# Expert numbers packed three to a table value: one register load a chunk instead of three, split by shifts and masks

## The chip, the cores and the metric

One core of one Trainium2 chip runs the kernel. The metric is the device time of one execution in microseconds (us), the median over several runs. The engines are PE (TensorE: matmuls; PEld is its weight load), DVE (VectorE), ACT (ScalarE), POOL (GpSimd) and SP (SyncE, which only issues transfers). A "q" behind an engine's name marks its instruction queue, which also executes loads of registers and arithmetic on registers.

## What is computed

The input x holds 4 x 1024 tokens of width 128. Cut to its core, the reference is:

```python
x = x + 0.5 * ffn(layernorm(x))
x = x + attn(layernorm(x))        # causal linear attention, 16 heads of 8
x = x + 0.5 * ffn(layernorm(x))   # the same weights again

def ffn(x):
    shared = gelu(x @ ws1 + bs1) @ ws2 + bs2
    aff = softmax(x @ Wr + br)              # 31 experts
    vals, idx = top_k(aff, 3)
    routed = sum over the 3 chosen experts e of vals_e * (gelu(x @ We1[e] + Be1[e]) @ We2[e] + Be2[e])
    return shared + routed + x
```

All weights are float32, and each expert is a 128 x 128 and a 128 x 128 matrix.

## The kernel before

The 4096 tokens are 32 tiles of 128, in two groups of 16 tiles. Each of the two feed-forward layers does both groups, so there are four expert runs: 0 and 1 in the first layer, 2 and 3 in the second. Around them stand routing, the shared expert and the attention.

**Routing (`route`, L1147 on the vector engine).** Every token gets three slots in a DRAM buffer that is sorted by expert, where every expert's slots are padded to whole tiles of 128. There are 78 slot tiles. The vector engine computes the expert number of each slot tile (L1177), a matmul with the identity turns this column into a row (L804 and on), and L1192 copies the row as 128 int32 values a group into `expert_tab` in SBUF. POOL then scatters each token's row to its slots, 48 indirect transfers for each group (L455).

**Expert runs (`run_experts`).** 78 slot tiles are 26 chunks of three tiles. For each chunk SP loads 192 KB of sorted rows (L386), PE transposes them (L876), the vector engine copies the transposes out of PSUM into `xsT` (L1244) and copies the three experts' weights (128 x 257 each) from the resident table `experts` into a ring (L1238). PE does the first product (L896), ACT the GELU (L635), PE the second product (L883), ACT copies the result (L521) and stores it (L621). The weight copy takes its source address from a register that holds the expert number. The numbers come into registers by `expert_ids_of` (L1226 to L1233): the load at L1230 brings 6 values ahead of chunk 0, 3 ahead of chunk 1, and then 12 values ahead of every fourth chunk (9 the last time). So a run has eight loads: 6, 3, five times 12, and 9 values. Each is one instruction of the vector engine's queue, and the program order puts it between the `xsT` copy of one chunk and the weight copies of the next. At each weight copy the queue also computes the address from the register (at L1238 as well).

`chunk_steps` (L262) runs most of the chunks in a loop of four chunks on every engine. In run 1, the vector engine has extra work in the last 16 chunks (L1261 and on): additions of gathered results into x, and the normalization of the first tokens of the attention.

**Order on POOL.** POOL works through one fixed list: constants, scatter of run 0, scatter of run 1, gather of run 0's results (48 indirect transfers, L468), then the outer products of the attention (L479), among which the gather of run 1 and the scatter of run 2 are spread; after the attention the rest of scatter 2, scatter 3, gather 2, gather 3. The gather of a run waits until all chunks of this run are stored. SP starts to load the chunks of a run when its scatter has landed. The attention starts when run 1 is stored, since it uses the buffers of the runs again.

The change touches `expert_tab`'s declaration, the constants on POOL (L413 to L444), the matmul that turns the column of expert numbers into a row, L1192, and `expert_ids_of`.

Of the kernel before, what the change touches and what calls it, by code (L numbers as in the profile page):

```python
# [13 lines left out]
P = 128  # L14
# [6 lines left out]
def macaron_kernel(nc, x_in, qkv_w, qkv_b, out_w, out_b, ws1, bs1, ws2, bs2,  # L21
# [32 lines left out]
    RING = 4  # L54
    RP = 32
    W_COLS = 2 * F + 1
    assert D == P and F == P and SLOT_TILES % CH == 0 and (CHUNKS - 2) % RING == 0
    HEAD_CUTS = [(0, 6), (6, 11), (11, 16)]
    CUTS = len(HEAD_CUTS)
# [13 lines left out]
    with ExitStack() as ctx:  # L73
        def sb(name, shape, dt=F32):
            return ctx.enter_context(nc.sbuf_tensor(name, shape, dt))
# [68 lines left out]
        slots = sb("slots", [P, TILES, TOPK], U32)  # L144
        ended = sb("ended", [P, E])
        tile_expert = sb("tile_expert", [P, 1])
        expert_tab = sb("expert_tab", [1, GROUPS * P], I32)
        y_tok = sb("y_tok", [P, TILES, TOPK, D])


# [261 lines left out]
        def _(pool):  # L412
# [4 lines left out]
            def link(ins):  # L417
# [11 lines left out]
            pool.memset(v_aug[:], 1.0)  # L429
            pool.memset(gates[:], 1.0)  # L430
            pool.iota(expert_ids[:], [[1, E]], base=0, channel_multiplier=0, allow_small_or_imprecise_dtypes=True)
            link(pool.iota(row_id[:], [[1, 1]], base=0, channel_multiplier=1, allow_small_or_imprecise_dtypes=True))
            pool.affine_select(out=ident[:], in_=ident[:], compare_op=ALU.not_equal, fill=1.0, base=0,
                               pattern=[[-1, P]], channel_multiplier=1)
# [3 lines left out]
            pool.affine_select(out=before[:], in_=before[:], compare_op=ALU.is_ge, fill=0.0, base=-1,  # L438
                               pattern=[[1, P]], channel_multiplier=-1)

            link(pool.affine_select(out=head_mask[:], in_=head_mask[:], compare_op=ALU.is_ge, fill=0.0, base=0,
                                    pattern=[[-HD, HEADS], [0, HA]], channel_multiplier=1))
            pool.affine_select(out=head_mask[:], in_=head_mask[:], compare_op=ALU.is_ge, fill=0.0, base=HD - 1,
# [268 lines left out]
        def _(pe):  # L712
# [44 lines left out]
            def route(q):  # L757
# [43 lines left out]
                for s in range(1, GT):  # L801
# [2 lines left out]
                                    start=False, stop=s == GT - 1, skip_group_check=True)  # L804
                ins.then_inc(ranks_done, 1)
                pe.wait_ge(tile_expert_ready, q + 1)
                pe.matmul(bank[6][0:1, P:2 * P], tile_expert[:], ident[:], start=True, stop=True
                          ).then_inc(expert_row_done, 1)

            def shared_h(q, j):  # L810
# [186 lines left out]
        def _(dve):  # L997
# [149 lines left out]
            def route(q):  # L1147
# [3 lines left out]
                def link(ins):  # L1151
                    link_filled(q, ins)
# [36 lines left out]
                    link(dve.tensor_reduce(slot_f[:, a:b, :], hot_slots[:, a:b, :, :], AXX, ALU.add))  # L1189
                    dve.tensor_copy(slots[:, first + a:first + b, :], slot_f[:, a:b, :]).then_inc(slots_ready, 1)  # L1190
                dve.wait_ge(expert_row_done, q + 1)
                link(dve.tensor_copy(expert_tab[0:1, g * P:g * P + P], bank[6][0:1, P:2 * P]))  # L1192

            def shared(q):

# [26 lines left out]
            def run_experts(q):  # L1222

                g = q % GROUPS

                def expert_ids_of(c, n, i):  # L1226

                    at = g * P + c * CH
                    at = slice(at, at + n * CH) if isinstance(i, int) else bass.ds(i * (RING * CH) + at, n * CH)
                    _, ids = nc.values_load_multi_w_load_instructions(  # L1230
                        expert_tab[0:1, at], engines=(mybir.EngineType.DVE,), min_val=0, max_val=E - 1,
                        skip_runtime_bounds_check_because="the table's values are capped at E - 1")
                    return {c + k: ids[k * CH:(k + 1) * CH] for k in range(n)}  # L1233

                def weights(C, i):
                    wait_chunks(dve, y_done, C - RING + 1, i)
                    for u, e in enumerate(ids[C - q * CHUNKS]):
                        ins = dve.tensor_copy(w_ring[:, C % RING, u:u + 1, :], experts[:, bass.ds(e, 1), :])  # L1238
                    ins.then_inc(weights_copied, 1)

                def turned(C, i):
                    wait_chunks(dve, xs_transposed, C + 1, i)
                    wait_chunks(dve, h_done, C - 1, i)
                    dve.tensor_copy(xsT[:, C % 2, :], bank[C % 2][:, 0:CH * P]).then_inc(xsT_ready, 1)  # L1244

                ids = {}

                def step(C, i, head, tail):

                    c = C - q * CHUNKS  # L1250
                    if c < 2 or (c - 2) % RING == 0:
                        a, b = (0, 2) if c == 0 else (2, 3) if c == 1 else (c + 1, min(c + 1 + RING, CHUNKS))
                        ids.update(expert_ids_of(a, b - a, i))
                    if head:
                        weights(C, i)
                        turned(C, i)
                    if not tail:
                        weights(C + 1, i)
                        turned(C + 1, i)
                    k = c - (CHUNKS - 4 * RING)  # L1260
                    if q == 1 and 0 <= k < 2 * TOPK:  # L1261
                        if k % 2 == 0 and k:
                            dve.wait_ge(dve_step, quad_step[0])
                        quad_step[0] = mark(add_choice(0, 0, k // 2, (2 * (k % 2), 2 * (k % 2) + 1)))
                    elif q == 1 and k >= 2 * TOPK:
                        k -= 2 * TOPK
                        for k in (TOPK,) if k == 0 else range(TOPK - 1 + 2 * k, TOPK + 1 + 2 * k):
                            if k < QUAD_STAGES:
                                quad_stage(0, 0, k)

                if q == 0:
                    dve.wait_ge(experts_loaded, 16 * N_EXPERT_W)
                chunk_steps(dve, q, step)
# [170 lines left out]
```

## Time and profile before

| | us |
|---|---|
| median of the runs | 734.48 |
| lowest and highest of 3 runs | 730.66, 740.83 |
| span of the profiled execution, first to last instruction | 725.1 |

The profile lists no further time for the profiled execution than its span; the median of the runs lies 9.4 us above it, for what lies around the span.

| | PE | PEld | DVE | ACT | POOL |
|---|---|---|---|---|---|
| busy, us | 496.4 | 388.3 | 480.0 | 248.0 | 486.2 |
| share of the span | 68% | 54% | 66% | 34% | 67% |

Register loads and register arithmetic are in the trace, but they don't count as busy. No engine is busy throughout, so the order of time has to be read from the chain that ended last and from the waits of the stages. The runs stand at about 105 to 170 us (run 0), 170 to 237 (run 1), 523 to 586 (run 2) and 587 to 648 (run 3).

### The profile page before, as it was taken

Reading aid. Unit: us, or ns where it says so; the run is one execution under the profiler, and the core shown is the slowest. Engines: PE = TensorE matmul, PEld = TensorE weight load, DVE = VectorE, ACT = ScalarE, POOL = GpSimd, SP = SyncE. Lnnn points to the kernel's source line nnn. Section 1 sums busy time; section 2 is a strip of 40 time slices with the busy share of each in tenths; the row PEclk is TensorE's granted clock in tenths of the full one; section 3 lists DMA queues with packets and bytes.
Section 4 is the critical chain, followed back from the end, with each engine's and each line's share of the span. In section 5 each row is a group of like instructions: output and inputs, shape, how many; then the busy total and the mean of one; then the engine's idle time right before and its main releaser. Section 6 shows DMA issues by size and latency. Waiting matters only on the chain.

```text
span 725.1 us, 10888 instructions
## 1 busy us (share of the span) xinstructions
PE 496.4 (68%) x2877; PEld 388.3 (54%) x2877; DVE 480.0 (66%) x1598; ACT 248.0 (34%) x713; POOL 486.2 (67%) x461
## 2 busy tenths in 40 slices
PE   3938618777787788887866888886376787789200
PEld 3636418777687345454643554555266776777200
DVE  6885805357466497999988878997743565442762
ACT  3323005455454332222322222333045555463000
POOL 2077877772777666664778566587777727777774
PEclk9966758899999797887757878995599999999755
DMA  6997136767875100000120000001377678862342
GB/s 193 304 314 220 42 104 198 208 193 199 214 207 156 41 2 14 23 22 15 42 52 11 0 16 22 23 30 52 95 203 216 191 203 218 219 160 52 85 104 62
DMA packets 125869, 85.59 MB, mean 118 GB/s; under 512 B 10270, under 2 KB 117186, under 8 KB 125826
## 3 DMA queue, kind: packets, MB, share of 16 engines
q1 hardware_dynamic: 71938, 39.45, 19.0%
q0 software_dynamic: 12288, 25.19, 12.8%
q10 hardware_dynamic: 41600, 20.45, 10.3%
q8 instruction: 18, 0.29, 0.2%
q14 instruction: 25, 0.20, 0.1%
HBM read 39.70 MB, written 45.35 MB: 117 GB/s over the span
## 4 chain that ended last, share of the span: by engine, by line
PE 32%; DVE 22%; POOL 18%; DVEq 12%; issue 11%; DMA 3%; ACT 2%; POOLq 0%; SPq 0%; ACTq 0%
POOL y_tok L468 10%; DVEq L1230 10%; POOL xs_rows L455 7%; PE bank L896 7%; PE bank L918 6%; PE bank L883 5%; PE bank L876 3%; DVE num_den L1363 3%; DVE xsT L1244 2%; PE bank L733 2%; DVE hot_slots L1358 2%; DVE w_ring L1238 1%; PE bank L960 1%; DVE x L1278 1%; DVE quad_a L1026 1%
## 5 line engine op out<-in xcount | busy, mean ns | idle before, releaser
L455 POOL DMA_INDIRECT xs_rows<-xn,slots x192 | 193.3, 1007 | 86.3 <-issue 56.3
L468 POOL DMA_INDIRECT y_tok<-ys_rows,slots x192 | 190.7, 993 | 79.7 <-issue 54.7
L635 ACT ACTIVATE hT<-bank,w_ring 128x128 f32<-128x128 f32 x312 | 92.0, 366 | 157.6 <-PE bank L896 156.9
L1238 DVE COPY w_ring<-experts 128x257 f32 x312 | 77.5, 302 | 93.0 <-issue 73.2
L896 PE MATMUL bank<-xsT,w_ring 128*128 128x128 f32 x624 | 95.8, 293 | 56.7 <-DVE xsT L1244 56.7
L896 PEld LDWEIGHTS bank<-xsT,w_ring 128*128 128x128 f32 x624 | 83.8, 204 | 63.5 <-DVE xsT L1244 63.3
L479 POOL TENSOR_TENSOR w_ring<-qk,v_aug 128x1152 f32<-128x1152 f32 x32 | 70.4, 2199 | 62.9 <-ACT qk L554 62.8
L883 PE MATMUL bank<-w_ring,hT 128*128 128x128 f32 x624 | 91.3, 284 | 1.2 <-ACT hT L635 1.2
L918 PE MATMUL bank<-w_ring,tri 128*128 128x360 f32 (+1 forms) x192 | 83.2, 578 | 4.3 <-POOL w_ring L479 3.3
L1244 DVE COPY xsT<-bank 128x384 f32<-128x384 f32 x104 | 57.3, 551 | 41.3 <-PE bank L876 41.0
L883 PEld LDWEIGHTS bank<-w_ring,hT 128*128 128x128 f32 x624 | 82.0, 200 | 2.2 <-ACT hT L635 2.0
L876 PE MATMUL bank<-ident,xs_in 128*128 128x128 f32 x312 | 54.4, 288 | 27.7 <-DMA xs_in<-xs_rows 27.7
L1358 DVE TENSOR_TENSOR hot_slots<-bank,qk 128x360 f32<-128x360 f32 (+1 forms) x96 | 50.3, 550 | 26.3 <-PE bank L918 25.5
L521 ACT ACTIVATE ys_out<-bank 128x384 f32<-128x384 f32 (+1 forms) x112 | 56.6, 505 | 9.4 <-PE bank L883 5.1
L918 PEld LDWEIGHTS bank<-w_ring,tri 128*128 128x128 f32 x192 | 40.9, 228 | 30.5 <-issue 20.6
L876 PEld LDWEIGHTS bank<-ident,xs_in 128*128 128x128 f32 x312 | 40.3, 151 | 28.8 <-issue 27.9
L1278 DVE SCALAR_TENSOR_TENSOR x<-y_tok,half_gate,x 128x128 f32<-128x128 f32 x144 | 45.3, 371 | 15.2 <-DMA y_tok<-ys_rows,slots 14.3
L1363 DVE TENSOR_REDUCE num_den<-hot_slots 128x144 f32<-128x1152 f32 x32 | 43.2, 1349 | 0.5
L521 ACT ACTIVATE q_oT<-bank 128x256 f32<-128x256 f32 (+1 forms) x34 | 12.6, 372 | 87.3 <-PE bank L944 82.8
L753 PE MATMUL bank<-ident,xn 128*128 128x128 f32 x80 | 17.3, 381 | 26.1 <-DVE xn L1069 21.8
L733 PE MATMUL bank<-attn_wT,ys_out 128*128 128x384 f32 x64 | 33.0, 603 | 2.6 <-ACT ys_out L521 1.9
L928 PEld LDWEIGHTS bank<-v_aug,qk 128*128 128x128 f32 x64 | 13.4, 217 | 32.4 <-DVE state L1381 24.9
(154 smaller groups left out, 759.3 us busy)
## 6 DMA issues: line engine op xcount, KB each, us to landing
xs_in<-xs_rows SPq DMA_DIRECT2D x104, 192.0 KB
ys_rows<-ys_out ACTq DMA_DIRECT2D x104, 192.0 KB
xs_rows<-ys_out SPq DMA_DIRECT2D x2, 4992.0 KB, 26.2
xs_rows<-xn,slots POOLq DMA_INDIRECT x192
y_tok<-ys_rows,slots POOLq DMA_INDIRECT x192, 2.6
out_dram<-x SPq DMA_DIRECT2D x7, 256.0 KB, 2.4
x<-in_L_attn_x_dram SPq DMA_DIRECT2D x2, 512.0 KB, 4.6
out_dram<-x SPq DMA_DIRECT2D x4, 64.0 KB, 1.6
```

What stands on the lines that cost most here:

```text
L455: pool.indirect_dma_start(xs_rows[g], bass.IndirectOffsetOnAxis(slots[:, n, k:k + 1], 0), xn[:, n, :], None).then_inc(xs_scattered[g], 16)
L468: pool.indirect_dma_start(y_tok[:, g * GT + t, k, :], None, ys_rows[g], bass.IndirectOffsetOnAxis(slots[:, g * GT + t, k:k + 1], 0)).then_ ...
L479: pool.tensor_tensor(kv[:, n % 2, :, :, :], k.unsqueeze(2).broadcast_to([P, HEADS, HA, HD]), v_aug[:, n % 2, :, :].unsqueeze(3).broadcast_ ...
L521: return act.activation(dst, src, ACT.Copy)
L635: ins = act.activation(hT[:, C % 2, u * P:(u + 1) * P], bank[2 + C % 2][:, u * P:(u + 1) * P], ACT.Gelu, bias=w_ring[:, C % RING, u, 2 * F ...
L876: ins = pe.transpose(bank[C % 2][:, u * P:(u + 1) * P], xs_in[:, r, u, :], ident[:])
L883: ins = pe.matmul(bank[4 + C % 2][:, u * P:(u + 1) * P], hT[:, C % 2, u * P:(u + 1) * P], w_ring[:, C % RING, u, F:2 * F], start=True, sto ...
L896: ins = pe.matmul(bank[2 + C % 2][:, u * P:(u + 1) * P], w_ring[:, C % RING, u, 0:F], xsT[:, C % 2, u * P:(u + 1) * P], start=True, stop=True)
L918: pe.matmul(bank[2 + c][:, 0:(b - a) * HA * HD], tri[:], kv[:, n % 2, a:b, :, :].rearrange("p h e d -> p (h e d)"), start=True, stop=True) ...
L1230: _, ids = nc.values_load_multi_w_load_instructions(expert_tab[0:1, at], engines=(mybir.EngineType.DVE,), min_val=0, max_val=E - 1, skip_r ...
L1238: ins = dve.tensor_copy(w_ring[:, C % RING, u:u + 1, :], experts[:, bass.ds(e, 1), :])
L1244: dve.tensor_copy(xsT[:, C % 2, :], bank[C % 2][:, 0:CH * P]).then_inc(xsT_ready, 1)
```

## The change

A value of the table now holds the three expert numbers of one chunk, five bits each: e0 + 32 e1 + 1024 e2. The matmul that turned the column of numbers into a row by the identity now takes a constant matrix `pack` of 128 x 26 in which column c has 1, 32 and 1024 in rows 3c, 3c+1 and 3c+2; POOL makes it among its constants. The table shrinks to 26 values a group. A load brings 2, 1, five times 4, and 3 values instead of 6, 3, five times 12, and 9. Each weight copy takes its expert number out of the loaded register by a shift and a mask.

```diff
+    ID_BITS = 5
...
-        expert_tab = sb("expert_tab", [1, GROUPS * P], I32)
+        pack = sb("pack", [P, CHUNKS])
+        expert_tab = sb("expert_tab", [1, GROUPS * CHUNKS], I32)
...
+            pool.memset(pack[:], 0.0)
...
+            for u in range(CH - 1):
+                link(pool.affine_select(out=pack[:], in_=pack[:], compare_op=ALU.not_equal,
+                                        fill=float(2 ** (ID_BITS * u)), base=-u, pattern=[[-CH, CHUNKS]],
+                                        channel_multiplier=1))
+            pool.affine_select(out=pack[:], in_=pack[:], compare_op=ALU.not_equal,
+                               fill=float(2 ** (ID_BITS * (CH - 1))), base=1 - CH, pattern=[[-CH, CHUNKS]],
+                               channel_multiplier=1)
...
-                pe.matmul(bank[6][0:1, P:2 * P], tile_expert[:], ident[:], start=True, stop=True
+                pe.matmul(bank[6][0:1, P:P + CHUNKS], tile_expert[:], pack[:], start=True, stop=True
                           ).then_inc(expert_row_done, 1)
...
-                link(dve.tensor_copy(expert_tab[0:1, g * P:g * P + P], bank[6][0:1, P:2 * P]))
+                link(dve.tensor_copy(expert_tab[0:1, g * CHUNKS:(g + 1) * CHUNKS], bank[6][0:1, P:P + CHUNKS]))
...
-                    at = g * P + c * CH
-                    at = slice(at, at + n * CH) if isinstance(i, int) else bass.ds(i * (RING * CH) + at, n * CH)
-                    _, ids = nc.values_load_multi_w_load_instructions(
-                        expert_tab[0:1, at], engines=(mybir.EngineType.DVE,), min_val=0, max_val=E - 1,
-                        skip_runtime_bounds_check_because="the table's values are capped at E - 1")
-                    return {c + k: ids[k * CH:(k + 1) * CH] for k in range(n)}
+                    at = g * CHUNKS + c
+                    at = slice(at, at + n) if isinstance(i, int) else bass.ds(i * RING + at, n)
+                    _, packed = nc.values_load_multi_w_load_instructions(
+                        expert_tab[0:1, at], engines=(mybir.EngineType.DVE,), min_val=0,
+                        max_val=2 ** (ID_BITS * CH) - 1,
+                        skip_runtime_bounds_check_because="each of the CH numbers in a value is at most E - 1")
+                    return {c + k: [((v >> (ID_BITS * u)) & (2 ** ID_BITS - 1)).with_bounds(min_val=0, max_val=E - 1)
+                                    for u in range(CH)] for k, v in enumerate(packed)}
```

## Rows read from the trace of the kernel before

**Rows 1.** The chain that ended last: shares of the span by line.

```profile
POOL y_tok L468 10%; DVEq L1230 10%; POOL xs_rows L455 7%; PE bank L896 7%; PE bank L918 6%; PE bank L883 5%; PE bank L876 3%; DVE num_den L1363 3%; DVE xsT L1244 2%; PE bank L733 2%; DVE hot_slots L1358 2%; DVE w_ring L1238 1%; PE bank L960 1%; DVE x L1278 1%; DVE quad_a L1026 1%
```

**Rows 2.** Chain in order of time (start, us, what), one stall of run 0.

```profile
150.69 4.38 DVEq L1230
...
156.53 0.94 PE bank L896 x6
```

**Rows 3.** Waits of PE's weight loads: us in total, times, longest.

```profile
PEld bank L896 <- DVE xsT L1244: 63.3, 27, 4.1
```

**Rows 4.** L1230: ns min/median/max; values a load: 12, 12, 9, 3, 3.

```profile
L1230 DVEq TENSOR_LOAD <-expert_tab x5: 2733/3921/4295, 174.6 to 214.8; - x5
L1230 DVEq TENSOR_LOAD <-expert_tab x5: 3077/4425/5015, 527.5 to 567.1; - x5
L1230 DVEq TENSOR_LOAD <-expert_tab x1: 2951/2951/2951, 160.3 to 160.3; - x1
L1230 DVEq TENSOR_LOAD <-expert_tab x1: 745/745/745, 172.7 to 172.7; - x1
L1230 DVEq TENSOR_LOAD <-expert_tab x1: 1379/1379/1379, 588.1 to 588.1; - x1
```

**Rows 5.** Windows, runs 0-3: stretch, length, busy PE/PEld/DVE/ACT/POOL, clock, DMA share, GB/s.

```profile
110.57:160.34 49.77, 37.87 (x302) 36.68 (x301) 23.94 (x80) 25.43 (x80) 37.89 (x40) 0.93 0.70 198
174.58:226.08 51.50, 39.96 (x307) 38.67 (x306) 29.29 (x112) 26.05 (x83) 39.03 (x40) 0.90 0.72 195
527.50:576.48 48.98, 34.64 (x302) 33.45 (x302) 23.86 (x81) 25.33 (x81) 37.40 (x39) 1.00 0.71 201
590.19:637.54 47.35, 35.82 (x297) 34.50 (x296) 24.55 (x82) 25.07 (x80) 34.60 (x36) 0.96 0.77 204
```

**Rows 6.** Timeline of PE in run 0: first products of neighbouring chunks.

```profile
159.97 0.83 PE L896 MATMUL bank<-xsT,w_ring 128*128 128x128 f32 x6
...
161.64 0.83 PE L896 MATMUL bank<-xsT,w_ring 128*128 128x128 f32 x6
```

**Rows 7.** Timeline of POOL: ends of scatters, starts of gathers, first outer product.

```profile
162.25 0.96 POOL L455 DMA_INDIRECT xs_rows<-xn,slots  x1 [0.30 <-issue]
175.17 0.98 POOL L468 DMA_INDIRECT y_tok<-ys_rows,slots  x1 [11.96 <-DMA ys_rows<-ys_out]
...
236.16 0.94 POOL L468 DMA_INDIRECT y_tok<-ys_rows,slots  x1 [0.30 <-issue]
243.72 2.17 POOL L479 TENSOR_TENSOR w_ring<-qk,v_aug 128x1152 f32<-128x1152 f32 x1 [6.62 <-ACT qk L554]
...
579.74 0.96 POOL L455 DMA_INDIRECT xs_rows<-xn,slots  x1 [0.30 <-issue]
592.27 0.97 POOL L468 DMA_INDIRECT y_tok<-ys_rows,slots  x1 [11.57 <-DMA ys_rows<-ys_out]
...
655.05 0.94 POOL L468 DMA_INDIRECT y_tok<-ys_rows,slots  x1 [0.30 <-issue]
```

**Rows 8.** Queue instructions on registers at the weight copies: ns min/median/max.

```profile
L1238 DVEq FUSED_REGOPS  x312: 57/57/65, 89.6 to 641.6; - x156
```

**Rows 9.** First PE work of the kernel (timeline).

```profile
10.73 1.94 PE L753 MATMUL bank<-ident,xn 128*128 128x128 f32 x8 [10.73 <-DVE xn L1069]
```

**Rows 10.** Timeline of POOL: the constants' last instruction.

```profile
5.20 0.45 POOL L443 TENSOR_SCALAR_AFFINE_SELECT head_mask<-head_mask 128x144 f32<-128x144 f32 x1
```

**Rows 11.** Timeline, start of run 1: SP's first loads, PE's first transposes.

```profile
164.84 7.20 SPq L386 DMA_DIRECT2D xs_in<-xs_rows  x6
...
170.35 0.82 PE L876 MATMUL bank<-ident,xs_in 128*128 128x128 f32 x6
```

**Rows 12.** Chain: first chunk's load of run 0, last store of run 3.

```profile
103.69 3.42 DMA xs_in<-xs_rows
...
648.11 2.92 DMA ys_rows<-ys_out
```

**Rows 13.** The page's 40 slices of the span: GB/s moved by DMA.

```profile
GB/s 193 304 314 220 42 104 198 208 193 199 214 207 156 41 2 14 23 22 15 42 52 11 0 16 22 23 30 52 95 203 216 191 203 218 219 160 52 85 104 62
```

## The prediction

> **What bounds the kernel now.** I read the engines' busy shares first: no engine is above 68%, so busy time doesn't tell the bound. The chain that ended last does, by stage. POOL's transfers and the register load L1230 are its largest lines, 10% each; 10% of 725.1 us is some 73 us [rows 1]. Next I read the chain in order of time inside an expert run. A load of twelve values holds the vector engine's queue for 4.38 us; only then can the weight copies and the `xsT` copy be issued, and PE's first product behind them starts at 156.53 [rows 2]. The waits say the same in sum: PE's weight loads at L896 stood 63.3 us behind `xsT`, 27 times, on average 2.34 us [rows 3]. Between stalls PE takes 161.64 - 159.97 = 1.67 us a chunk, 6.68 us for four chunks [rows 6], where the windows show 49.77 / 5 = 9.95, 10.30, 9.80 and 9.47 us for four chunks in runs 0 to 3 [rows 5]. So in the runs the load, and behind it PE, is the bound.
>
> Around the runs POOL is. It sits idle 11.96 us between scatter 1 and gather 0, and 11.57 us between scatter 3 and gather 2, each time until a run is stored; the other rows follow each other at 0.30 us [rows 7]. What the runs give back beyond these two gaps meets POOL's own list. That is the heart of the sum.
>
> **The load.** Twenty loads fall from twelve values to four, four from nine to three, and those of six and three ahead of a run to two and one. Twelve values take 2.73 to 5.02 us, with medians of 3.92 and 4.43 in two runs; nine took 2.95 once; three took 0.75 at the least and 1.38 at the most [rows 4]. Four values are bounded by the shortest load of three, 0.75, and by a third of the longest of twelve, 5.02 / 3 = 1.67. I take a third of the lower median, 1.3 us, which is also near the longest load of three. Some 2.6 to 3.1 us a group of four chunks then leave the queue, and the late thing is PE's own pace or the vector engine's work.
>
> The Trainium skill puts a bulk load of registers at some 200 ns a register (Runtime: NRT & Kernel Launch, "Instruction fetch mechanics"). Twelve would take 2.4 us by it and four an estimated 0.8. The trace's median of 3.92 us is 327 ns a value, so it disagrees in size [rows 4]; with the page's price the sum would come out as in the rival "no stall left" below.
>
> **Shifts and masks.** Each of the 312 weight copies has one fused register instruction of 57 ns now [rows 8]. Shift and mask should be one more such pair. Below, it costs nothing: the queue issues ahead while the copy before still executes. Above, two unfused steps of 57 ns with as much again between them, 0.2 us a copy, 2.4 us a group. I take 0.07 us a copy, near the row's 57 ns: 0.9 us a group. Register pressure is no reason for more, as fewer values are held.
>
> **A group of four chunks after.** The vector engine is busy 23.94 / 5 = 4.8 us a group in run 0 [rows 5]. With 1.3 of load and 0.9 of register work it is 7.0; PE wants 6.68 [rows 6]. The two nearly tie and disturb each other, so I take 7.2. In run 1 the extra additions make 29.29 / 5 = 5.9 us of busy time, and 8.1 in all. Five groups save 49.77 - 36 = 13.8 us in run 0, 51.50 - 40.5 = 11.0 in run 1, 13.0 in run 2 and 47.35 - 36 = 11.3 in run 3. The nine-value load behind them shortens by two thirds of 2.95 = 2.0, of which I count 1.2, since the stalls are shorter than the loads [rows 3, 4]. The loads of six and three lie beside the wait for a run's first rows: nothing.
>
> **What of it reaches the end, first layer.** Run 0 would be stored 15 us earlier than 175.17, at 160.2; but scatter 1 ends at 162.25 + 0.96, so POOL starts gather 0 at 163.5 and ends 236.16 + 0.94 - 11.7 = 225.4 [rows 7]. Run 1 can't start before scatter 1 has landed: SP issued its first load at 164.84 already [rows 11], with 3.42 us to land as in run 0 [rows 12], 168.3; PE began at 170.35 [rows 11]. I count 1.5 us for this. So the end of run 1, and the first outer product of the attention behind it, move by 1.5 + 11.0 + 1.2 = 13.7 us, from 243.72 to 230.0. POOL is free at 225.4, 4.6 us sooner, so all of the 13.7 us counts. The attention itself and the second routing only shift.
>
> **Second layer.** Measured in the old times, run 2 would be stored at 592.27 - 13.0 - 1.2 = 578.1, but POOL issues scatter 3 until 580.70. Gather 2 starts at 581.0 instead of 592.27: 11.3 us. Gather 3 began at 655.05 right behind gather 2 [rows 7], while run 3's last store landed at 648.11 + 2.92 = 651.03 [rows 12]; at 643.8 it needs run 3 by then, and this is stored near 651.0 - 12.5 = 638.5. So the tail moves by POOL's gap alone, 11.3 us, and 1 to 3 us of runs 2 and 3 go unused.
>
> **The small parts.** `pack` costs POOL one fill and three selects. Each is bounded by the 0.45 us of the head mask's select, so below 2 us with their links; POOL's constants end at 5.65 [rows 10], and PE's first work waits for the vector engine until 10.73 [rows 9]: hidden, and if it were not, 2 us. The matmul and the copy of the row shrink from 128 to 26 columns, once a routing. I count nothing, between a loss of 0 and a gain of 0.3 us each.
>
> **Sum.** 13.7 + 11.3 = 25.0 us: the span falls from 725.1 to 700.1. The page gives no time of the profiled execution beyond its span; the median of the runs is 9.4 us above it, and I carry this over: 734.5 - 25.0 = 709.5.
>
> **Rivals.** *No stall left.* If loads of four take 0.8 us and the register work hides, a group takes PE's 6.7 us, in run 1 some 7.2. The attention starts 1.5 + 15.5 + 1.2 = 18.2 us earlier, where POOL stops it at 243.72 - 225.4 = 18.3; the tail stays at 11.3. Time 705. For it: the shortest load of three took 0.75 [rows 4]. Against: per value, the loads of nine and twelve in the middle of a run cost more. More than 29.6 us can't be gained, as POOL's list has no other gap in these stages.
>
> *A load's time is that of the traffic, not of its count.* Twelve values took from 2.73 to 5.02 us, a spread as large as the third hoped for, and three took 0.75 or 1.38 [rows 4]. If four need 2.3 us, a group takes 8.1 (run 1: 9.1). Run 1 gives 1.5 + 6.0 + 0.8 = 8.3, run 2 8.5 + 0.8 = 9.3 of the gap: 17.6 in all, 717. The Trainium skill has a floor of some 600 ns for such a load (DMA: Bandwidth & Descriptors, "Latency and other measured facts"). The 0.75 us for three agrees with a floor; no load of one or two stands in this trace.
>
> *Transfers become the bound.* Four chunks move 4 x 384 KB in and out; at 7.2 us, with POOL's 64 KB every 1.26 us, this is about 270 GB/s, where 204 GB/s show a DMA share of 0.77, so 265 at a share of 1 [rows 5]. Against: slices of 304 and 314 GB/s [rows 13]. At 250 GB/s a group takes 7.9: 8.5 + 9.5 + 1.5 = 19.5 us saved, 715.
>
> *Slower: the split is dear.* The queue does the shifts and masks one by one at the copies, with their moves, each behind the one before. It decides from the point where load, copies and split exceed the old group: 1.3 + 4.8 + 12x = 9.8, x = 0.31 us a copy. At 0.4 us a group takes 10.9, runs 0 to 3 each last some 5 us longer, and gathers and attention wait for two of them in a row in both layers: 20 us, 754. For it: 312 copies on the engine that is the bound. Against: the address work of today is 57 ns.
>
> **Chances.** Forecast 0.58 (705 to 714), no stall left 0.16, load stays long 0.13, transfers 0.07, slower 0.06. The range: below, the 705 less 4 us for the spread of the runs (730.66 to 740.83); above, past 717 towards the case with both costly ends, load 1.67 and split 0.2: a group of 8.9 (run 1: 10.0), some 10 us saved, 724. Both ends together are unlikely, so I stop at 722. So 700 to 722; outside lie the slower case and tails. A measurement tells about 2% from no change: 719.8. Faster 0.83, same 0.11, slower 0.06.
>
> **What would show it.** Loads of four near 1.3 us; PE's waits behind `xsT` at L896 down from 63 us to under 15; groups of 7.2 us; both of POOL's gaps gone, with the tail then a row of gathers at 0.30 us; one more register instruction a copy. Wrong if loads stay above 2 us, if PE waits for `xs_in` in the middle of a run, or if one of POOL's gaps remains.

## The result and the profile after

| | before | after |
|---|---|---|
| median of the runs, us | 732.57 | 695.77 |
| lowest and highest (4 runs each), us | 727.37, 740.83 | 691.68, 699.18 |
| span of the profiled execution, us | 725.1 | 692.6 |

The medians lie 36.8 us apart. The ratio is 0.954, with an interval of 0.949 to 0.959: faster, by some 34 us of 732.57. Ratios, and the time of e1 below, leave out executions that took over 1.5% longer than the fastest of the same kernel, as the 740.83 did. The forecast was 709.5 us with a range of 700 to 722. So the sign was right, and the time lies 13.7 us below the forecast and below the range.

I read the page first, the busy shares and the chain that ended last. The register load L1240 (L1230 before) has fallen from 10% of the chain to 2%, and POOL's two lists of transfers have grown from 17% to 21% [rows 1].

```profile
PE 488.1 (70%) x2877; PEld 382.2 (55%) x2877; DVE 494.4 (71%) x1598; ACT 246.8 (36%) x713; POOL 485.8 (70%) x465
...
POOL y_tok L478 13%; POOL xs_rows L465 8%; PE bank L906 6%; PE bank L928 5%; PE bank L893 4%; DVE num_den L1375 3%; DVE hot_slots L1370 3%; PE bank L886 3%; DVEq L1240 2%; PE bank L743 2%; DVE x L1290 2%; DVE xsT L1256 1%; PE bank L970 1%; PE bank L812 1%; DVE top_id L1147 1%
```

Next the loads of four values in runs 0 to 3 (ns min/median/max). They take some 1.5 us, against 3.92 and 4.43 us for twelve [rows 4].

```profile
L1240 DVEq TENSOR_LOAD <-expert_tab x5: 1085/1448/1726, 109.7 to 139.4; - x5
L1240 DVEq TENSOR_LOAD <-expert_tab x5: 977/1648/1732, 171.7 to 201.9; - x5
L1240 DVEq TENSOR_LOAD <-expert_tab x5: 1000/1545/1818, 507.4 to 537.2; - x5
L1240 DVEq TENSOR_LOAD <-expert_tab x5: 975/1406/1755, 568.6 to 597.8; - x5
```

PE's weight loads at L906 wait 14.6 us behind `xsT` where they waited 63.3 [rows 3].

```profile
PEld bank L906 <- DVE xsT L1256: 14.6, 22, 1.8
```

The windows of runs 0 to 3 (columns as in rows 5) are 36 to 38 us long where they were 47 to 52. Divided by five, a group of four chunks takes 7.32, 7.69, 7.38 and 7.28 us. The mean granted clock of PE is 0.98 to 1.00 in all four, where it was 0.90 to 1.00 [rows 5].

```profile
109.71:146.33 36.62, 35.16 (x304) 34.24 (x304) 26.00 (x81) 25.39 (x81) 28.03 (x29) 0.98 0.91 256
171.66:210.12 38.46, 36.08 (x313) 35.06 (x313) 30.92 (x111) 25.94 (x84) 29.61 (x30) 0.99 0.91 253
507.37:544.27 36.90, 34.51 (x302) 33.50 (x302) 26.11 (x81) 25.44 (x81) 28.06 (x30) 1.00 0.89 253
568.64:605.03 36.39, 34.21 (x300) 33.23 (x300) 25.20 (x80) 25.17 (x80) 27.55 (x30) 1.00 0.91 253
```

Last, POOL's timeline at the two places where it used to wait [rows 7]. Scatter 1 ends at 163.70 and gather 0 begins at 164.00; scatter 3 ends at 560.06 and gather 2 begins at 560.36. Both gaps are down to the usual 0.30 us, and POOL comes to the first outer product 0.63 us before its input is there.

```profile
162.74 0.96 POOL L465 DMA_INDIRECT xs_rows<-xn,slots  x1 [0.30 <-issue]
164.00 0.98 POOL L478 DMA_INDIRECT y_tok<-ys_rows,slots  x1 [0.30 <-issue]
...
224.63 0.94 POOL L478 DMA_INDIRECT y_tok<-ys_rows,slots  x1 [0.30 <-issue]
226.20 2.17 POOL L489 TENSOR_TENSOR w_ring<-qk,v_aug 128x1152 f32<-128x1152 f32 x1 [0.63 <-ACT qk L564]
...
559.10 0.96 POOL L465 DMA_INDIRECT xs_rows<-xn,slots  x1 [0.30 <-issue]
560.36 0.97 POOL L478 DMA_INDIRECT y_tok<-ys_rows,slots  x1 [0.30 <-issue]
```

These rows and rows 7 cut the span into four stretches, in us. The third column is a second profile of the kernel before (experiment e9 below).

| stretch | before | before, again | after | before less after | forecast |
|---|---|---|---|---|---|
| start to the first outer product | 243.72 | 243.37 | 226.20 | 17.5 | 13.7 |
| from there to the end of scatter 3 | 336.98 | 330.98 | 333.86 | 3.1 | 0 |
| POOL's gap ahead of gather 2 | 11.57 | 16.72 | 0.30 | 11.3 | 11.3 |
| gather 2 to the end | 132.83 | 134.03 | 132.24 | 0.6 | 0 |
| span | 725.1 | 725.1 | 692.6 | 32.5 | 25.0 |

### The profile page after: what moved, and what is told of

Same layout as the page of the kernel before. It is cut to its first block, busy times and chain, and to the rows that moved or that the text cites. A ratio compares the mean times of both kernels' runs of the same rounds, so it can differ in the third digit from the quotient of the medians.

```text
span 692.6 us, 11415 instructions
## 1 busy us (share of the span) xinstructions
PE 488.1 (70%) x2877; PEld 382.2 (55%) x2877; DVE 494.4 (71%) x1598; ACT 246.8 (36%) x713; POOL 485.8 (70%) x465
## 3 DMA queue, kind: packets, MB, share of 16 engines
q10 hardware_dynamic: 41600, 20.45, 10.5%
## 4 chain that ended last, share of the span: by engine, by line
PE 29%; DVE 27%; POOL 22%; issue 12%; DVEq 3%; DMA 3%; ACT 2%; POOLq 0%; ACTq 0%
POOL y_tok L478 13%; POOL xs_rows L465 8%; PE bank L906 6%; PE bank L928 5%; PE bank L893 4%; DVE num_den L1375 3%; DVE hot_slots L1370 3%; PE bank L886 3%; DVEq L1240 2%; PE bank L743 2%; DVE x L1290 2%; DVE xsT L1256 1%; PE bank L970 1%; PE bank L812 1%; DVE top_id L1147 1%
## 5 line engine op out<-in xcount | busy, mean ns | idle before, releaser
L1250 DVE COPY w_ring<-experts 128x257 f32 x312 | 87.6, 323 | 38.2 <-issue 22.5
L906 PE MATMUL bank<-xsT,w_ring 128*128 128x128 f32 x624 | 93.4, 288 | 8.8 <-DVE xsT L1256 8.7
L906 PEld LDWEIGHTS bank<-xsT,w_ring 128*128 128x128 f32 x624 | 81.8, 200 | 14.9 <-DVE xsT L1256 14.6
L893 PE MATMUL bank<-w_ring,hT 128*128 128x128 f32 x624 | 87.2, 276 | 1.2 <-ACT hT L645 1.2
L893 PEld LDWEIGHTS bank<-w_ring,hT 128*128 128x128 f32 x624 | 78.1, 192 | 2.0 <-ACT hT L645 2.0
```

Source lines behind the costliest of these rows:

```text
L893: ins = pe.matmul(bank[4 + C % 2][:, u * P:(u + 1) * P], hT[:, C % 2, u * P:(u + 1) * P], w_ring[:, C % RING, u, F:2 * F], start=True, sto ...
L906: ins = pe.matmul(bank[2 + C % 2][:, u * P:(u + 1) * P], w_ring[:, C % RING, u, 0:F], xsT[:, C % 2, u * P:(u + 1) * P], start=True, stop=True)
```

## The experiments

The theory after the result: a load of twelve holds the queue so long that PE runs dry; loads of four don't; and then POOL's list sets the end. Open was how much belongs to the load's size, how much to the split, whether packing is needed at all, whether POOL really is the next bound, and why more came out than the "29.6 us" that I had called the most. The medians of the kernel before beside the three groups of runs were 730.13 (e1 to e4), 732.05 (e5 to e8) and 732.23 (e9 to e11).

### The size of a load: e1, e10, e8

e1 is the packed kernel, but a load brings three times as many registers, of which the first are used; e10 brings twice as many. So that these loads stay inside it, the table has 64 values, zero where nothing stands (as in e7 and e8).

```diff
-                    at = slice(at, at + n) if isinstance(i, int) else bass.ds(i * RING + at, n)
+                    at = slice(at, at + 3 * n) if isinstance(i, int) else bass.ds(i * RING + at, 3 * n)   # e10: 2 * n
...
-                                    for u in range(CH)] for k, v in enumerate(packed)}
+                                    for u in range(CH)] for k, v in enumerate(packed[:n])}
```

e8 is e1 without the split; it leaves out the shifts and masks, so that all three tiles of a chunk use the first tile's expert number.

```diff
-                    return {c + k: [((v >> (ID_BITS * u)) & (2 ** ID_BITS - 1)).with_bounds(min_val=0, max_val=E - 1)
-                                    for u in range(CH)] for k, v in enumerate(packed)}
+                    return {c + k: [v] * CH for k, v in enumerate(packed[:n])}
```

> The packed kernel, but each load brings three times as many table values as it uses (6, 3, 12 and 9 again, the others unused). Theory (the gain is the shorter load alone): loads of twelve take 3.5 to 4.5 us again, a group of four chunks takes 10 to 10.5 us, POOL's gap ahead of gather 2 is back at 11 us or more, and the time is that of the kernel before or up to 1.5% above it (ratio 1.00 to 1.015), since the shifts stay. Rival (the small table, the packed matmul or the fewer live registers bring part of it): ratio 0.97 or less.

> The packed kernel, but each load brings twice as many table values as it uses (8 where the packed kernel brings 4 and the one above 12). Theory (the length of one load decides, by what PE's pace doesn't cover): loads of 2.5 to 3.0 us, a group of 8.6 to 9.4 us, a mean clock in the runs below that of the packed kernel's 0.98 to 1.00, POOL's gap ahead of gather 2 back at 3 to 8 us; time 712 to 728. Rival (a step: stalls of this length cost nothing or all of it): below 700 or above 740.

> The packed kernel with loads of twelve registers (as in the kernel with long loads above, which took 750) and without the shifts and masks: only the first expert number of a chunk is in the table and all three tiles of the chunk use it. Theory (the split added its time behind each long load, and PE came back from the longer stalls at a lower granted clock): groups near 9.9 us, mean granted clock in the runs 0.9 or more, time 726 to 736. Rival (the long unused loads cost by themselves, with the pad in the table or the registers): time 744 or more.

e1's four runs took 741.15, 747.77, 752.29 and 752.43 us. The first two give 744.5, 1.02 of the 729.4 us that the kernel before took beside them by the same rule, where I had expected 1.015 at the most. Two runs give no interval, but the lowest of the four lies above the highest of the kernel before, 734.11. The groups are longer than expected too, 10.8 to 11.6 us and not 10 to 10.5. e10 measured 712.04, ratio 0.978 [0.965, 0.992], the low end of what I expected, with groups of 8.6 to 9.5 us (8.6 to 9.4 expected). e8 measured 732.18, ratio 1.004 [0.999, 1.009], the time of the kernel before. e10's loads of eight in run 0, and the gap that it leaves POOL ahead of gather 2, where I had expected 3 to 8 us:

```profile
L1240 DVEq TENSOR_LOAD <-expert_tab x5: 2004/2958/3419, 110.0 to 146.4; - x5
...
577.12 0.97 POOL L478 DMA_INDIRECT y_tok<-ys_rows,slots  x1 [8.92 <-DMA ys_rows<-ys_out]
```

e1's runs 0 and 2, and how PE comes back from two stalls in run 2:

```profile
109.66:167.33 57.67, 43.31 (x305) 42.12 (x304) 25.89 (x82) 25.93 (x81) 40.26 (x42) 0.82 0.63 178
534.21:592.31 58.10, 42.57 (x302) 41.37 (x302) 24.92 (x81) 26.15 (x81) 40.73 (x42) 0.85 0.62 178
...
551.27 1.65 PE L906 MATMUL bank<-xsT,w_ring 128*128 128x128 f32 x6 [3.38 <-DVE xsT L1256]
552.71 1.49 PE L893 MATMUL bank<-w_ring,hT 128*128 128x128 f32 x6
...
554.40 0.83 PE L906 MATMUL bank<-xsT,w_ring 128*128 128x128 f32 x6
...
563.06 0.94 PE L906 MATMUL bank<-xsT,w_ring 128*128 128x128 f32 x6 [3.50 <-DVE xsT L1256]
```

With everything else packed, the time goes with the number of registers in a load: four 695.8, eight 712.0, twelve 744.5 us, and POOL's gap ahead of gather 2 with it: 0.30, 8.92 and 19.24 us. That settles the load as the cause. The rows of e1 show a second cost that my sum didn't have. After 3.38 us without work PE's first product takes 1.65 us instead of 0.83, twice as long: the granted clock from 551.27 to 552.71 is 0.50, which is 1.2 GHz instead of 2.4. The next product is slow too; from 554.40 to 556.00 the clock is 1.00, and a product takes 0.83 again. Not every stall has this price: behind 3.50 us without work, in the same run, the first product takes 0.94. Over the window of run 0 the granted clock is 0.82, and PE is busy 43.31 us for 305 matmuls where the packed kernel needs 35.16 for 304.

e8's runs had clocks of 0.82 to 0.93 and groups of 9.9 to 11.7 us; I had expected 9.9 and a clock of 0.9 or more. So the time came out as expected, but not from the groups that I had worked it out from. Beside e1 it says that with loads of twelve the split costs some 12 us (744.5 - 732.18), or 9.7 by the two spans, 746.0 and 736.3; neither figure has an interval.

### Fewer values, or only shorter holds: e4, e2, e11

e4 is the kernel before, unpacked, with one load of three values ahead of every chunk instead of twelve ahead of every fourth. e2 is the same edit in the packed kernel: one value ahead of every chunk. e11 is e2 with `MOVES = 3` instead of 2, the number of POOL's transfers that follow each outer product of the attention.

```diff
-                    if c < 2 or (c - 2) % RING == 0:
-                        a, b = (0, 2) if c == 0 else (2, 3) if c == 1 else (c + 1, min(c + 1 + RING, CHUNKS))
+                    if c + 1 < CHUNKS:
+                        a, b = (0, 2) if c == 0 else (c + 1, c + 2)
...
-        MOVES = 2
+        MOVES = 3   # e11 alone
```

> The kernel before, unpacked, with one load of three values ahead of each chunk instead of twelve every fourth. The summed time of the loads stays near 98 us if a value costs about 0.3 us in any load. Theory (what counts is how long the vector engine's queue is held at one time against the slack that PE leaves, and the sum against PE's pace): loads of 0.75 to 1.1 us, a group of 8.4 to 9.0 us instead of 9.9, time 8 to 14 us below the kernel before (ratio 0.98 to 0.99). Rival (only the number of values counts): ratio 1.00. Other rival (only the longest single stall counts, below 1.2 us all hidden): ratio 0.955.

> The packed kernel with one load of one value ahead of each chunk instead of four values every fourth chunk. Loads should take 0.3 to 0.45 us and fit beside PE's work, so that a group takes 6.8 to 7.0 us instead of 7.3. Theory (POOL's list is now the bound around the runs): the end moves by less than 1.5 us against the changed kernel, ratio to the kernel before 0.950 to 0.956. Rival (the length of the expert runs still sets the end): runs 1 and 2 are 2 us shorter each and the end moves by 3 to 5 us, ratio 0.947 or less.

> One packed value ahead of each chunk, and POOL issues three instead of two of its indirect transfers behind each outer product of the attention from the sixth on, so that 11 fewer of gather 1 and of scatter 2 are left for the stretch behind the attention. Theory (POOL's list bounds that stretch, but scatter 3 also waits for its slots, which came only 3 us ahead of it): 1 to 4 us less than the kernel with one value a chunk, ratio 0.945 to 0.952. Rival (the attention's outer products come later by the third transfer): no gain or a loss, ratio 0.955 or more.

e4 measured 700.74 us, ratio 0.963 [0.952, 0.973]. I had expected 0.98 to 0.99, so this theory missed, and the rival with 0.955 was near: most of the gain comes without any packing. All its loads together take longer than before's, 100 of about 1.04 us, some 104 us against 98.0, yet a group takes 7.48 to 8.12 us. Its loads, its PE waits, run 0, and the vector engine around one load:

```profile
L1230 DVEq TENSOR_LOAD <-expert_tab x100: 742/1035/1583, 89.5 to 614.0; - x100
...
PEld bank L896 <- DVE xsT L1244: 17.5, 38, 1.3
...
112.07:149.45 37.38, 36.49 (x310) 34.81 (x310) 24.41 (x80) 25.69 (x82) 28.47 (x29) 0.99 0.92 254
...
L1230 DVEq TENSOR_LOAD <-expert_tab x1: 997/997/997, 132.3 to 132.3; - x1
...
132.55 0.55 DVE L1244 COPY xsT<-bank 128x384 f32<-128x384 f32 x1
133.46 0.70 DVE L1238 COPY w_ring<-experts 128x257 f32 x3 [0.36 <-issue]
```

The load runs from 132.3 to 133.3, and the `xsT` copy from 132.55 to 133.10, inside it. The engine still has work that was issued before, so a load of 1.0 us costs 0.36 us of idle time. In the kernel before, the load of 4.38 us that starts at 150.69 [rows 2] leaves the engine idle for 4.46 us:

```profile
155.31 0.70 DVE L1238 COPY w_ring<-experts 128x257 f32 x3 [4.46 <-issue]
```

There PE waits 2.3 us on average and 4.1 at the longest [rows 3], in e4 1.3 at the longest. The price is the length of one hold, not the sum of all loads.

e2 measured 695.70 us, ratio 0.957 [0.947, 0.968], the same as packed. Its loads, its run 0, and POOL at the first outer product:

```profile
L1240 DVEq TENSOR_LOAD <-expert_tab x100: 301/313/1031, 86.9 to 603.7; - x100
...
109.44:143.55 34.11, 34.11 (x304) 34.11 (x304) 27.76 (x81) 25.57 (x81) 25.93 (x27) 0.99 0.92 266
...
223.33 0.94 POOL L478 DMA_INDIRECT y_tok<-ys_rows,slots  x1 [0.30 <-issue]
225.37 2.17 POOL L489 TENSOR_TENSOR w_ring<-qk,v_aug 128x1152 f32<-128x1152 f32 x1 [1.09 <-ACT qk L564]
```

PE is busy for the whole window, 34.11 of 34.11 us, 6.82 us a group, and runs 0 to 3 are shorter than the packed kernel's by 2.5, 1.3, 2.8 and 2.3 us. The time doesn't move: gather 2 starts 0.30 us behind scatter 3 in both. e11 measured 699.57 us, ratio 0.960 [0.948, 0.972]: no gain, where I had expected 1 to 4 us less than e2. The rows that it takes out of POOL's list behind the attention lengthen the attention instead: from the first to the last outer product of its second half it takes 107.5 us where e2 takes 96.5. POOL then waits 12.45 us for slots, and gather 2 starts at 567.57 where e2's starts at 558.70.

### The price of the split: e3, e7

e3 is the packed kernel without the split: as in e8 it leaves out the shifts and masks, and the three tiles use the first tile's expert number. e7 adds four more register steps to each of the 312 weight copies, an "or" with registers that hold zero and are loaded once a run.

```diff
+                def dear(e):
+                    for z in zeros_of_table:
+                        e = e | z
+                    return e.with_bounds(min_val=0, max_val=E - 1)
```

> Leaves out the shifts and masks: the table holds only the first expert number of a chunk and all three tiles of the chunk use it. Same number of loads and copies as the changed kernel. Theory: the split costs 0.04 us for each of the 520 register steps, a good part of it hidden, so a group shortens by 0.2 to 0.6 us and, with POOL as the bound, the end moves by less than 1.5 us (ratio 0.950 to 0.956). Rival (the split is a noticeable loss): the end moves by 4 us or more, ratio under 0.949.

> The packed kernel with four more register steps for each weight copy (an OR with a register that holds zero). Theory: in the 12 copies of a group these steps of 0.045 us are exposed, 2.0 to 2.4 us a group, so a group takes 9.2 to 9.8 us and POOL's gap ahead of gather 2 comes back by about 5 us; time 707 to 716. Rival (the queue hides them behind the copies): time below 699. Other rival (each step costs 0.1 us or more with its gap): time above 725.

e3 measured 694.54 us, ratio 0.955 [0.945, 0.965]: with loads of four the split costs nothing that can be measured, though groups take 6.90 to 7.30 us without it. e7 measured 727.35, ratio 0.997 [0.993, 1.001]. Its groups of 9.50 to 10.00 us came near the 9.2 to 9.8 that I had expected; the time did not, since I had expected 707 to 716. Three weight copies in a row in the kernel before and in the packed kernel, two of e7, and e7's gap ahead of gather 2:

```profile
209.94 0.69 DVE L1238 COPY w_ring<-experts 128x257 f32 x3
...
127.69 0.88 DVE L1250 COPY w_ring<-experts 128x257 f32 x3
...
547.65 0.29 DVE L1254 COPY w_ring<-experts 128x257 f32 x1 [0.30 <-issue]
548.24 0.30 DVE L1254 COPY w_ring<-experts 128x257 f32 x1 [0.30 <-issue]
...
595.88 0.97 POOL L478 DMA_INDIRECT y_tok<-ys_rows,slots  x1 [11.36 <-DMA ys_rows<-ys_out]
```

The copies follow each other at 0.59 us, against a median of 0.28 in the packed kernel and 0.21 before: four steps cost 0.31 us a copy, about 0.08 each. With groups as long as before's, POOL's gap is back at 11.36 us, and the time is before's. So the rival "slower: the split is dear" had its turning point about right (0.31 us a copy by its working, 0.31 + 0.07 = 0.38 measured at equal time); the split that was built stays far below it.

### Is POOL the bound? e5, e6

Three more indirect gathers, into a buffer that nothing reads, stand ahead of gather 0 and ahead of gather 2: in the packed kernel (e5) and in the kernel before (e6). Like the gathers, they wait until the run is stored.

```diff
+                if row == 0 and q % 2 == 0:
...
+                    for r in range(3):
+                        pool.indirect_dma_start(spare[:, r, :], None, ys_rows[g],
+                                                bass.IndirectOffsetOnAxis(slots[:, g * GT + r, 0:1], 0)
+                                                ).then_inc(spare_done, 16)
```

> The packed kernel with three more indirect gathers on POOL, into a spare buffer, ahead of gather 0 and again ahead of gather 2: 3 x 1.26 = 3.8 us of POOL time in each place. Theory (POOL's list bounds both places after the change): the first outer product of the attention comes 3.0 to 3.8 us later and gather 3 ends 3.8 us later still, so the span grows by 6.5 to 8 us, time 701 to 705. Rival (the expert runs still bound): growth below 2 us.

> The kernel before with the same two times three more gathers on POOL. Theory: they fall into POOL's gaps of 12 us ahead of gather 0 and gather 2 in part only, as these gaps end when the run is stored and the gathers wait for that too; so gather 2 and 3 end 3.8 us later, while the attention, which waited 6.6 us for run 1, starts when it did. The time grows by 2.5 to 5 us, about half of what the packed kernel shows, ratio 1.003 to 1.007. Rival (POOL bounds both places in the kernel before as well): growth of 6.5 us or more.

e5 measured 701.53 us, ratio 0.961 [0.952, 0.970]; e6 measured 732.82, ratio 1.003 [0.998, 1.007]. In e5's trace the stretch from the end of scatter 1 to the first outer product grows from 62.5 to 66.1 us, and that from scatter 3 to gather 2 from 0.3 to 4.1, 7.4 us in all; the medians differ by 5.8. POOL's rows in e5, at the first outer product and ahead of gather 2:

```profile
228.91 0.94 POOL L487 DMA_INDIRECT y_tok<-ys_rows,slots  x1 [0.30 <-issue]
229.87 2.19 POOL L498 TENSOR_TENSOR w_ring<-qk,v_aug 128x1152 f32<-128x1152 f32 x1
...
565.99 0.98 POOL L480 DMA_INDIRECT spare<-ys_rows,slots  x1 [0.30 <-issue]
569.79 0.95 POOL L487 DMA_INDIRECT y_tok<-ys_rows,slots  x1 [0.30 <-issue]
```

The outer product now waits for nothing but POOL itself, and three rows push gather 2 by three rows, 3.8 us. So POOL's list bounds the packed kernel at these two places.

e6 doesn't show that the kernel before is free of this bound. The six rows cost it 0.8 us by the medians, less than I had expected (2.5 to 5), but the interval of the ratio runs from a gain of 1 us to a loss of 5. In its trace the rows come behind a wait for the run's stores and push gather 2 by 3.88 us:

```profile
597.08 0.97 POOL L470 DMA_INDIRECT spare<-ys_rows,slots  x1 [15.53 <-DMA ys_rows<-ys_out]
...
600.96 0.94 POOL L477 DMA_INDIRECT y_tok<-ys_rows,slots  x1 [0.30 <-issue]
```

From there to the end it takes 132.9 us, as in the kernel before (132.8 and 134.0), and its first outer product at 246.21 waits for POOL alone. So from gather 2 on POOL's list sets the end of either kernel. What the change takes away is the time in which POOL stands idle ahead of it: 15.53 us in e6, 0.3 in the packed kernel.

### The kernel before once more: e9

This is the kernel before, unchanged.

> The kernel before once more, unchanged, for a second profile. Theory (behind its long stalls PE comes back at a granted clock that differs from execution to execution, and the first profile was one of the quicker ones): windows of five 12-value loads between 47 and 56 us, the longer ones at the lower mean clock (0.82 to 0.88), the shorter ones at 0.93 to 1.00; POOL's gap ahead of gather 2 between 11 and 18 us; span 722 to 735. Rival (the first profile is typical and the extra gain of the packed kernel lies elsewhere): windows within 1 us of 49.8, 51.5, 49.0 and 47.4 and a gap of 11 to 12 us.

e9 measured 726.88 us with a span of 725.1, the same as the first profile, but it is put together in another way (the third column of the table above). Runs 2 and 3 of e9, POOL ahead of gather 2, and how PE comes back from a stall of run 2 in e9 and in the first profile:

```profile
521.37:576.58 55.21, 41.48 (x302) 40.30 (x302) 24.20 (x81) 25.74 (x81) 40.48 (x42) 0.85 0.65 184
589.96:639.01 49.05, 37.47 (x297) 36.12 (x296) 25.26 (x82) 25.11 (x80) 36.58 (x38) 0.93 0.73 203
...
591.07 0.97 POOL L468 DMA_INDIRECT y_tok<-ys_rows,slots  x1 [16.72 <-DMA ys_rows<-ys_out]
...
536.22 1.65 PE L896 MATMUL bank<-xsT,w_ring 128*128 128x128 f32 x6 [3.56 <-DVE xsT L1244]
...
542.60 0.94 PE L896 MATMUL bank<-xsT,w_ring 128*128 128x128 f32 x6 [3.58 <-DVE xsT L1244]
```

Run 2 takes 55.21 us at a clock of 0.85, where the first profile had 48.98 at 1.00 [rows 5]: the same code, with 6.8 us more busy time of PE for the same 302 matmuls. The stalls of the two windows are alike: ahead of L896 PE waits 1.26, 3.56, 3.78, 2.60 and 2.52 us in e9, and 1.50, 3.58, 3.02, 3.55 and 2.69 in the first profile. But behind 3.56 us the first product takes 1.65 us in e9, and behind 3.58 us it takes 0.94 in the first profile. Which stalls are followed by the lower clock, no run shows. POOL's gap, read as 11.57 us before the prediction [rows 7], is 16.72 here. The spans agree all the same, since run 2's window begins 6.1 us sooner in e9 and lasts 6.2 us longer.

## Why the prediction missed

Its mechanism held: loads of four near 1.3 us (1.5 measured), PE's waits under 15 us (14.6), groups of 7.2 us (7.32, 7.38, 7.28 outside run 1), both of POOL's gaps gone, transfers no bound (a DMA share of 0.89 to 0.91 at 253 to 256 GB/s). The register work is as dear as taken: the weight copies, at 0.21 us before, follow each other at 0.28, which is the 0.07 us a copy of the forecast. Only its form differs, as shift and mask are not one fused instruction but 520 plain ones of 45 ns. POOL's gap in the second layer went as forecast, 11.3 us against 11.27, in the profile from which it had been read. Of the 13.7 us by which the forecast missed, 7.5 lie in the spans (32.5 - 25.0: 3.8 in the first layer, 3.1 between the first outer product and scatter 3, 0.6 in the tail), 4.3 in the distance from span to median, and 1.9 in the kernel before, whose median came down from 734.48 to 732.57 with a fourth run. These terms missed:

**The first layer, 13.7 forecast, 17.5 measured.** The five groups of run 1 gave 13.0 us instead of 11.0, since a group takes 7.69 us and not 8.1. I had added the load and the register work to the vector engine's busy time, as if none lay beside the other; the load in e4 shows a whole copy inside it. The clock has a part in the 13.0: PE is busy 36.08 us in this window where it was busy 39.96 [rows 5]. The start of run 1 gave 2.75 us instead of 1.5: PE began at 167.60, 2.6 us after SP's first load of that run at 165.00, where I had taken 3.42 to land, and my own working, from 170.35 to 168.3, had been 2.05 before I rounded it down. The end of the run gave 1.55 instead of 1.2, and the last 0.2 lie between PE's start and the first load of four.

```profile
165.00 4.69 SPq L388 DMA_DIRECT2D xs_in<-xs_rows  x6
...
167.60 1.52 PE L886 MATMUL bank<-ident,xs_in 128*128 128x128 f32 x6 [12.34 <-issue]
```

**"The attention itself and the second routing only shift."** The stretch from the first outer product to scatter 3 was 3.1 us shorter. But it is 337.0 and 331.0 us in the two profiles of the kernel before, and the packed kernel's 333.9 lies between. No run shows that the change shortens it.

**"More than 29.6 us can't be gained."** The 29.6 was the sum of 18.3 and 11.3 us, both from the gaps of one execution. The second gap is 11.57, 16.72 and, with e6's spare rows behind it, 15.53 us in three profiles of the unpacked kernel. POOL's list was the right thing to look at; its slack is not one number. From the first outer product to gather 2 the two profiles of the kernel before take 348.6 and 347.7 us and the packed kernel 334.2, so this layer gave 13.5 to 14.4 us by them: the 11.3 was too small as a gain, and its match with the one gap is luck. The rival "no stall left" (18.2 us in the first layer) came nearest there.

**"9.4 us above it, and I carry this over."** Every run lasts some 1.8 us longer than its span (694.37 and 692.6, 726.88 and 725.1). The other 7.6 us of my 9.4 were no cost around the span: the profiled execution was one of the quicker ones of a kernel whose runs spread over 13 us. Against 732.57 that execution is 5.7 us quick (725.1 + 1.8), the one after is 1.4 us quick (694.37 against 695.77). So the medians differ by 4.3 us more than the spans do: 32.5 + 4.3 = 36.8. This part is the least certain: without the 740.83 the median of the kernel before is 730.66, and the 4.3 are 2.4.

Beside this stands a cost that I had left out: behind some of PE's stalls the work runs at the lower clock. Loads of twelve give windows with a clock anywhere from 0.82 to 1.00, and with it runs of 47 to 58 us; loads of eight give 0.91 to 1.00, and loads of four and less 0.97 to 1.00 in the windows above and in those of e3 (e7, whose dear split makes PE wait again, 0.92 to 1.00). Where a median execution of the kernel before loses the 4.3 us was not seen, as both of its profiles fell on quick ones; e6, with a span of 733.9 and clocks of 0.82 to 0.96, is the nearest. Why the split costs some 10 to 12 us with loads of twelve and nothing with loads of four also stays open; that the clock does it fits e1's 0.82 to 0.86 against e8's 0.82 to 0.93, but the two were not separated.

**The load's price.** The rival by which a load's time is that of the traffic falls: medians of 0.31, 1.04, 1.45, 2.96 and 4.11 us for one, three, four, eight and twelve values (e2, e4, and run 0 of after, e10 and e1) go with the count. What spreads the loads of one count, 2.73 to 5.02 us for twelve [rows 4], no run shows. The Trainium skill gives such a load a floor of some 600 ns (DMA: Bandwidth & Descriptors, "Latency and other measured facts"); e2's loads of one value took 0.301 us at the least and 0.313 in the median, so the measurement is below the floor and decides. The Trainium skill's 200 ns a register, given there with a view to the register loads that the runtime adds (Runtime: NRT & Kernel Launch, "Instruction fetch mechanics"), is less than any row here shows: 313 to 412 ns a value by the medians.

No version was faster than the packed kernel: e2 and e3 lie within its spread, and what is left between the runs is POOL's list.

## What to carry to other kernels

An in-order queue pays for the length of one hold, not for the sum: look for the longest instruction that stands in it, cut it so that the work already issued covers it, and only then think about making it cheaper (e4 got 29 us with more load time than before, where e2 got 34 beside the same runs). Before a gap in one trace becomes a cap on the gain, read it in more than one execution, and take the time around the span from runs that show both. What remains then is the next engine's fixed list. Three spare rows tell whether that list is the bound where it doesn't stand idle ahead of them, as in e5; behind an open wait, as in e6, they push what follows in any case.

## What the runs showed of the hardware

- A register load holds the vector engine's queue but not the engine: an `xsT` copy of 0.55 us ran wholly inside a load of 1.0 us, which left 0.36 us idle (e4).
- A load costs 0.31 us for one value and, by the medians, 0.33 to 0.41 us for each of three to twelve, nearly in proportion.
- Shift and mask are plain register instructions of 45 ns beside the fused one of 57 ns; exposed, a step costs about 0.08 us (e7).

```profile
L1250 DVEq ALU_OP  x520: 40/45/57, 89.1 to 608.8; - x174
L1250 DVEq FUSED_REGOPS  x312: 57/57/65, 89.2 to 608.8; - x156
```

- The same kernel, the same stage and equal work took 48.98 us at a clock of 1.00 and 55.21 at 0.85 (before and e9), with stalls of PE of nearly the same lengths: behind 3.58 us without work PE came back at 0.94 us a product, behind 3.56 us at 1.65. In the kernels with loads of twelve a stage differs by several us from one execution to the next; with loads of four no such difference was seen: the windows of the packed kernel and of e5 differ by 0.9 us at the most.
